# Preparing weights on POOL and ACT, with the first unit's inputs inside the attention and one projection moved to the end

**Profile.** One profiled execution on the slowest core, in us unless ns is written; L12 is line 12 of the kernel. 1 busy time (PEld: TensorE's weight loads), 2 busy tenths in 40 slices (PEclk: granted clock), 3 DMA queues, 4 the chain that ended last, 5 costly groups with the idle time before them and its releaser, 6 DMA issues.

```text
span 583.1 us, 9690 instructions
## 1 busy us (share of the span) xinstructions
PE 533.1 (91%) x3434; PEld 306.6 (53%) x3434; DVE 410.1 (70%) x732; ACT 319.3 (55%) x492; POOL 130.3 (22%) x187
## 2 busy tenths in 40 slices
PE   4999998999998967999999899999899999899567
PEld 3645554445554343457744457744457744467343
DVE  5667776799997484777888647888648789613581
ACT  1259999688896432346633536643536633536442
POOL 3323342224322310000008300008300008300130
PEclk9999999899999797999999999999999999999869
DMA  6997000010000000000000010000010000010001
GB/s 202 365 423 263 20 19 1 6 33 2 1 1 1 1 2 0 1 0 2 1 1 1 19 55 0 0 0 0 18 54 0 0 0 1 18 55 0 1 0 73
DMA packets 11824, 23.89 MB, mean 41 GB/s; under 512 B 1616, under 2 KB 6096, under 8 KB 10256
## 3 DMA queue, kind: packets, MB, share of 16 engines
q1 hardware_dynamic: 11376, 22.68, 10.6%
q10 hardware_dynamic: 416, 0.79, 0.4%
HBM read 19.26 MB, written 4.19 MB: 40 GB/s over the span
## 4 chain that ended last, share of the span: by engine, by line
PE 42%; issue 38%; DVE 7%; POOL 7%; ACT 5%; DMA 1%; DVEq 0%; POOLq 0%; ACTq 0%
PE ps L379 7%; PE ps L394 6%; POOL reg L348 5%; PE ps L614 5%; PE ps L581 4%; PE ps L412 4%; PE ps L591 4%; ACT scratch4k L731 3%; PE ps L433 2%; PE ps L551 2%; PE ps L457 1%; ACT reg L684 1%; POOL rstd L275 1%; DVE reg L1155 1%; PE ps L445 1%
## 5 line engine op out<-in xcount | busy, mean ns | idle before, releaser
L551 PE MATMUL ps<-wst 128*128 128x512 bf16 x512 | 116.5, 386 | 1.9 <-DVE su L1007 1.2
L895 DVE TENSOR_REDUCE reg<-ps 128x8 f32<-128x1024 f32 x64 | 77.9, 1222 | 31.9 <-PE ps L394 31.6
L348 POOL TENSOR_TENSOR reg<-reg,z_sc 128x1024 f32<-128x1024 f32 x27 | 58.4, 2197 | 137.4 <-DVE z_sc L1066 137.4
L551 PEld LDWEIGHTS ps<-wst 128*128 128x128 bf16 x512 | 49.6, 99 | 63.6 <-issue 5.1
L772 ACT ACTIVATE wst<-wst 128x512 f32<-128x512 f32 x64 | 40.3, 630 | 77.1 <-DVE wst L1023 77.1
L676 ACT ACTIVATE reg<-ps 128x1024 f32<-128x1024 f32 x64 | 65.8, 1030 | 28.7 <-PE ps L400 26.6
L394 PE MATMUL ps<-reg 32*128 32x256 f32 x512 | 77.7, 445 | 1.9 <-ACT reg L698 1.4
L379 PE MATMUL ps<-reg 32*128 32x512 f32 x256 | 76.8, 689 | 0.0
L581 PEld LDWEIGHTS ps<-had_f,wst 128*128 128x128 f32 x512 | 64.7, 192 | 17.5 <-issue 15.3
L581 PE MATMUL ps<-had_f,wst 128*128 128x128 f32 x512 | 67.0, 275 | 1.3 <-DVE wst L1028 1.3
L591 PE MATMUL ps<-reg,had_f 128*128 128x512 f32 x128 | 66.1, 599 | 0.0
(11 more groups left out here) (124 smaller groups left out, 741.9 us busy)
## 6 DMA issues: line engine op xcount, KB each, us to landing
wst<-in_w SPq DMA_DIRECT2D x12, 1024.0 KB, 16.9
out<-x_all SPq DMA_DIRECT2D x16, 256.0 KB, 2.0
x_all<-in_x SPq DMA_DIRECT2D x3, 1024.0 KB, 17.2
reg<-in_k_t SPq DMA_DIRECT2D x32, 32.0 KB, 2.0
reg<-in_v SPq DMA_DIRECT2D x4, 256.0 KB, 2.7
x_all<-in_x ACTq DMA_DIRECT2D x1, 512.0 KB, 4.5
x_all<-in_x ACTq DMA_DIRECT2D x1, 256.0 KB, 3.7
x_all<-in_x SPq DMA_DIRECT2D x1, 256.0 KB, 3.5
```

The lines of the kernel that those rows point to most:

```text
L348: pool.tensor_tensor(z, z, sc, ALU.mult).then_inc(sem("z_scaled"), 1)
L551: last = pe.matmul(ps[:, banks[ob % n], :], tern_gu[:, m, j, P * ob:P * ob + P], q1_t[:, j, :], start=(j == 0), stop=(j == NJ - 1))
L895: dve.tensor_reduce(neg_max[n % 2][:, g:g + 2, i:i + 2, :].rearrange("p g i a -> p i g a"), ps[:, row_banks(QUARTERS * n + k):row_banks(QU ...
```

**Timings so far.**

| What | Value |
|---|---|
| median time | 585.99 us |
| profiled execution: time, span | 584.94 us, 583.1 us |
| PE busy | 533.1 us, 91% |
| DVE busy | 410.1 us, 70% |
| ACT busy | 319.3 us, 55% |
| POOL busy | 130.3 us, 22% |
| mean granted clock of PE | 0.97 |

**Task.**

```python
def act_quant(x):
    scale = 127.0 / jnp.clip(jnp.max(jnp.abs(x), axis=-1, keepdims=True), EPS)
    return jnp.clip(jnp.round(x * scale), -128.0, 127.0) / scale

def weight_quant(w):
    scale = jnp.clip(jnp.mean(jnp.abs(w)), EPS)
    return jnp.clip(jnp.round(w / scale), -1.0, 1.0) * scale

def h_bitlinear(x, w):
    return jnp.einsum('bsh,oh->bso', act_quant(fwht(x)), weight_quant(w))

# w_gate, w_up: (2048, 512); w_down: (512, 2048)
x = x + jnp.tanh(g_xattn[0]) * attention(layernorm(x), ctx, ctx)
y = layernorm(x)
gate, up = h_bitlinear(y, w_gate), h_bitlinear(y, w_up)
x = x + jnp.tanh(g_ffn[0]) * h_bitlinear(jax.nn.silu(gate) * up, w_down)
```

**Change tried.** The down weights are loaded after the attention into the space that it leaves, and are summed, shifted and signed during the first unit's gate and up. All ternary weights are made in one way: POOL computes `w * w_inv + MAGIC` in halves of a chunk (1,024 columns), and ACT takes the sign of the difference to MAGIC. The sums of the gate and up weights are shared by ACT and DVE in steps 0 to 5. POOL normalises the queries, and the first unit's inputs up to two stages of their Hadamard transform (`front_rest`, steps 5 to 8). The row maxima are taken one PSUM bank at a time, and PE waits bank by bank. The first unit's inputs run inside steps 14 to 16. Unit 2's projection is moved behind the last transform, into the last unit's chain, and DVE and ACT do the last unit's scaling without POOL.

```diff
-        LAST_DVE, LAST_ACT, LAST_POOL = (0, 3, 5), (1, 7), (2, 4, 6)
+        LAST_DVE, LAST_ACT = (0, 2, 4, 5, 7), (1, 3, 6)
+        KEPT_OUT = {0: 1, 2: 2, 5: 3}
+        ABS_DVE = {b: (3 * b,) for b in range(5)}
+        ABS_ACT = {**{b: (3 * b + 1, 3 * b + 2) for b in range(5)}, 5: (15,)}
+        TERNARY = {7: (0, 1, 2), 8: (3, 4, 5), 9: (6, 7), 10: (8, 9), 11: (10, 11), 12: (12, 13), 13: (14, 15)}
+        MIDDLE = 6
+        FRONTS = {5: 0, 6: 1, 7: 2, 8: 3}
...
 # SyncE
-            for c in range(NCH):
+            for c in range(NGU):
                 sp.dma_start(w_chunk(c), w[:, c * CH:c * CH + CH]).then_inc(sem(f"w_in{c}"), 16)
...
+            sp.wait_ge(sem("pv_done"), 2 * NB)
+            for c in range(NGU, NCH):
+                sp.dma_start(w_chunk(c), w[:, c * CH:c * CH + CH]).then_inc(sem(f"w_in{c}"), 16)
...
 # POOL
+            def shift_weights(h):
+                m = h // 8
+                if h == 0 or h == 2 * NGU:
+                    pool.wait_ge(sem("inv_done"), 1 + h // (2 * NGU))
+                pool.tensor_scalar(w_half(h), w_half(h), w_inv[:, m:m + 1], MAGIC, ALU.mult, ALU.add
+                                   ).then_inc(sem("shifted"), 1)
...
+            def step(b):
                 split_max(b + 1)
+                for h in TERNARY.get(b, ()):
+                    shift_weights(h)
                 add_attention(b - 1, 0)
+                rsqrt_q(b + 4)
+                normalise_q(b + 4)
                 add_attention(b - 1, 1)
...
+                if b in FRONTS:
+                    front_rest(FRONTS[b])
...
             attention(step)
+            for h in range(2 * NGU, 2 * NCH):
+                shift_weights(h)
...
 # PE
-                    reach(pe, sem("max_done"), r if r >= LEAD else r - 2)
-                    for g in range(2):
-                        for m, i in enumerate(other):
+                    past = r - 1 if r >= LEAD else r - 3
+                    for m, i in enumerate(other):
+                        reach(pe, sem("max_done"), 2 * past + 1 + m)
+                        for g in range(2):
...
-                    last.then_inc(sem("rows_done"), 1)
+                        last.then_inc(sem("rows_done"), 1)
...
+                    if first and ob == 10:
+                        down_sum()
...
             pe.wait_ge(sem("exp_done"), QUARTERS * NB)
-            for tb in range(1, UB):
-                first_had(Index(None, tb), FIRST_BANKS[tb % 2])
-                if tb + 1 < UB:
-                    first_turn(Index(None, tb + 1), xn_first[tb + 1])
-                second_turn(Index(None, tb - 1), tb - 1)
-            second_turn(Index(None, UB - 1), UB - 1)
...
+            pe.wait_ge(sem("signed"), 2 * NGU)
+            gate_up(Index(None, 0), first=True)
+            pe.wait_ge(sem("signed"), 2 * NCH)
...
+            transform(kept_u, last_u)
+            gate_up(last_u, kept_u)
...
+            transform(last_u, None, RING)
+            down(kept_u, 0, q2_kept)
...
             pe.transpose(ps[0:NG, 4, 0:P], mz[:, :], ident_f[:, :]).then_inc(sem("c_t1"), 1)
+            down(kept_u, 1, q2_kept)
             chain_back(last_u)
+            down(kept_u, 2, q2_kept)
+            down(kept_u, 3, q2_kept)
             project_last(last_u)
...
 # ACT
             for ob in range(NC):
                 silu(Index(None, 0), ob)
+                if 1 <= ob <= 8:
+                    absolute(2 * NGU + ob - 1)
+                if ob >= 12:
+                    sign(2 * NGU + ob - 12)
+            for h in range(2 * NGU + 4, 2 * NCH):
+                sign(h)
...
 # DVE
-                dve.tensor_reduce(neg_max[n % 2][:, g:g + 2, i:i + 2, :].rearrange("p g i a -> p i g a"),
-                                  ps[:, row_banks(QUARTERS * n + k):row_banks(QUARTERS * n + k) + 2, :].rearrange(
-                                      "p i (g a t) -> p i g a t", g=2, a=2),
-                                  AX_X, ALU.max, negate=True).then_inc(sem("max_done"), 1)
+                for m in range(2):
+                    dve.wait_ge(sem("rows_done"), 2 * r + m + 1)
+                    dve.tensor_reduce(neg_max[n % 2][:, g:g + 2, i + m, :],
+                                      ps[:, row_banks(r) + m, :].rearrange("p (g a t) -> p g a t", g=2, a=2),
+                                      AX_X, ALU.max, negate=True).then_inc(sem("max_done"), 1)
...
-                if weights == "ternary":
-                    lower(b - 7)
+                for h in ABS_DVE.get(b, ()):
+                    absolute(h)
...
                 maximum(b + 2, 2)
-                if weights == "ternary":
-                    upper(b - 7)
```

More of the change, by code:

```diff
@@ L122, in flamingo_block @@
         sel_of = carve(2)
+        m8_first = carve(UB * T8).rearrange("p (b t) -> p b t", b=UB)
         assert at[0] <= 16384
-        xn_first = [wst[:, 12288 + 512 * i:12800 + 512 * i] for i in range(UB)]
+        xn_first = [wst[:, 17408 + 512 * i:17920 + 512 * i] for i in range(UB)]
         X = wst[:, 12288:20480].rearrange("p (g c t) -> p g c t", g=NG, c=NC)
@@ L192, in flamingo_block, with attention @@
         block = ctx.enter_context(nc.Block())
-        def attention(step, middle=None):
+        def attention(step):
             for b in range(17):
-                step(b, "sums" if 1 <= b <= 6 else "ternary" if 7 <= b <= 12 else None)
-                if b == 6 and middle:
-                    middle()
+                step(b)
         def exists(n):
@@ L330, in _ @@
-            for n in range(3):
-                rsqrt_q(n)
+                if b in FRONTS:
+                    front_rest(FRONTS[b])
+            rsqrt_q(0)
+            normalise_q(0)
+            rsqrt_q(1)
+            normalise_q(1)
             place_values(0)
+            rsqrt_q(2)
+            normalise_q(2)
             split_max(0)
             rsqrt_q(3)
+            normalise_q(3)
             attention(step)
+            for h in range(2 * NGU, 2 * NCH):
+                shift_weights(h)
@@ L340, in rsqrt4, with scale @@
                           "f_ve", "f_rs", 2)
-            def scale(u, pieces=range(8)):
+            def scale(u):
                 reach(pool, sem("c_sc"), u.times(1, 1))
-                for p in pieces:
+                for p in range(8):
                     z = Z[:, 8 * p:8 * p + 8, :]
@@ L443, in turn_max @@
                     pe.wait_ge(sem("qt_done"), n + 2)
+                if n == MIDDLE + 1:
+                    pe.wait_ge(sem("abs_act"), 11)
+                    pe.wait_ge(sem("abs_dve"), 5)
+                    pe.matmul(T_BANK[:, 256:256 + 2 * NGU], ones_f[:, :], part[:, 0:2 * NGU], start=True, stop=True)
                 for g in range(G):
@@ L458, in turn_queries, with early_turn, early_had, early_second @@
                 last.then_inc(sem("tq_done"), 1)
-            def step(b, weights):
+            def early_turn(tb):
+                if tb == 0:
+                    pe.wait_ge(sem("const_in"), 16 * 5)
+                    pe.wait_ge(sem("max_done"), 2 * QUARTERS * NB)
+                pe.wait_ge(sem("f_b2"), 2 * tb + 2)
+                reach(pe, sem("f_xt"), tb)
+                reach(pe, sem("f_sg"), tb - 1)
+                for j in range(NJ):
+                    last = pe.transpose(ps[:, 0, P * j:P * j + P], xn_first[tb][:, P * j:P * j + P], ident_f[:, :])
+                last.then_inc(sem("f_t1"), 1)
+            def early_had(tb):
+                pe.wait_ge(sem("f_xt"), tb + 1)
+                reach(pe, sem("f_qf"), tb)
+                for j in range(NJ):
+                    last = pe.matmul(ps[:, 1, P * j:P * j + P], xn_t[:, P * j:P * j + P], had_f[:, :], start=True, stop=True)
+                last.then_inc(sem("f_h"), 1)
+            def early_second(tb):
+                pe.wait_ge(sem("f_qb"), tb + 1)
+                pe.wait_ge(sem("f_xt"), min(tb + 2, UB))
+                pe.wait_ge(sem("f_dg"), 2 * tb + 2)
+                for j in range(NJ):
+                    pe.transpose(ps[:, 0, 64 * j:64 * j + 64].bitcast(BF16), q_b[:, P * j:P * j + P], ident_b[:, :])
+                pe.matmul(ps[:, 0, 256:256 + P], ones_f[:, :], diag[:, :], start=True, stop=True).then_inc(sem("f_t2"), 1)
+            def early_groups():
+                pe.wait_ge(sem("f_dg"), 2 * UB)
+                for tb in range(UB):
+                    last = pe.matmul(ps[0:NG, G_PLACE, 0:T8], gm[:, (UB - 1 - tb) * (P // T8):(UB - 1 - tb) * (P // T8) + NG],
+                                     m8_first[:, tb, :], start=(tb == 0), stop=(tb == UB - 1))
+                last.then_inc(sem("gm_done"), 1)
+            def step(b):
                 quarter(b, 0)
                 turn_out(b - 1, 0)
+                if b == 16:
+                    early_second(2)
+                    early_had(3)
                 weigh(b - 1, 1)
+                if b == 15:
+                    early_second(0)
+                    early_had(1)
                 quarter(b, 1)
                 turn_out(b - 1, 1)
+                if b == 14:
```

(142 more changed lines are left out.)

217 lines of the change are left out of this document (129 added, 88 removed).

**Outcome.** The edit saved 3.7% of the run time.

The kernel after takes 563.50 us (median of 4 runs, 563.32 to 568.54), against 585.65 us before (median of 4): a ratio of 0.963, with a 95% interval of 0.957 to 0.970. The profiled execution of it spans 561.5 us.

The account below looks back on a forecast made before the run. Bounds: PE nearly throughout the attention, a serial chain before the first gate and up, and the tail. Terms -4 -4 +3 -12 -3 +3 +1.5 -13 +3 = -25.5 give 560 us, range 546 to 576.

Parts of the forecast that it names:

- the attention: Attention steps: about 4 us from the stall awaiting 24 weight sums, another 4 from DVE freed of ternary weights.
- the projection gives 13 us and costs 3 in the tail: Unit 2's projection, before the last transform, fills tail holes: 13 us gained, 3 lost as DVE takes POOL's scaling share.
- the gap gives 12 us: Between the attention's last transposes and the first gate matmul: nearly all of 14.6 us goes, taken as 12 us.
- a faster start of the gate and up 3 more: First unit's gate and up, 30.64 us, starts at a slow pace after the gap: 3 us gained.
- the inputs inside the last steps cost 3 us: Attention steps 14 to 16: the first unit's inputs, moved there, give 3 us back.
- the down weights inside the gate and up cost 3 us behind it and 1.5 us within: First gate and up: eight POOL shifts of 1.2 us end about 3 us after the matmuls; ACT's added work costs 1.5.
- strongest way to be slower: Attention: POOL shifts cost 2.197 us, delaying maxima and first transform by 10 us; 594 us; slower by over 1%: 0.06.

**Why the prediction was right, and which term of it failed.**

The forecast was 560 us with a range of 546 to 576; measured were 563.5 us. Direction, size and the two main terms held. One term, the attention, was wrong by nearly all of its amount, and part of the agreement of the total is luck: in the profiles, 2.9 us of the gain lie in the uneven start of the attention, for which the forecast had no term.

**The main cause.** The time was won by taking two blocks of work off the serial chain. The first is the projection of the third unit, which stood between the last gate and up and the last transform: with it alone put back there, the stretch from the first transform to the last grew by 14.6 us (247.73 to 262.34 us) and the tail, from the last transform to the end, shrank by 2.5 us, so the move is worth about 12 us. The second is the making of the first unit's inputs behind the attention: in the change the gap from the last transposes of the attention to the first gate matmul fell from 14.62 to 3.26 us. With all of that work put behind the attention the gap was 24.3 us and the kernel took 581.16 us, 17.7 us more than the changed one.

**Forecast: the projection gives 13 us and costs 3 in the tail, since DVE takes POOL's share of the last scaling.** The sizes were right, 14.6 and 2.5 us by the run with the projection put back; the reason for the 3 was not. Against the kernel before, the tail grew by only 0.3 us (66.10 to 66.44), because the tail of that run, without the moved products but with DVE and ACT scaling alone, was itself 2.1 us shorter than before (63.98). PE's clock differs too: the granted clock was 1.00 (2.4 GHz) in the tail of the changed kernel, and 0.50 (1.2 GHz) from 550 to 560 us with the projection put back, where the first 16 matmuls of the last projection took 5.43 us instead of about 3.6. So some of what the products cost may have come back that way; this was not separated.

**Forecast: the gap gives 12 us, and a faster start of the gate and up 3 more.** Right for the changed kernel: 11.4 us, and 2.7 us (30.64 to 27.94). The second is not a firm gain. With the normalising of the queries on DVE, and with the subtraction left out on POOL, the first 80 of these matmuls took 19.11 us, where the same 80 took 17.21 us in the changed kernel; the mean granted clock from 185 to 215 us was 0.94 in both, against 1.00.

**Forecast: the inputs inside the last steps cost 3 us.** From the last transposes of the split maxima (one group of transposes per attention step) to the last of the attention it took 16.3 us before (194.07 to 210.41) and 19.2 us after (190.96 to 210.18), so 2.9 us. This agreement depends on the cut: from the transposes one step earlier it took 29.8 us before (from 180.60) and 29.3 us after (from 180.88). With all of the inputs behind the attention, the attention ended 7.2 us earlier than in the changed kernel.

**Forecast: the down weights inside the gate and up cost 3 us behind it and 1.5 us within.** It was 6.4 us, and all of it behind. Nothing was lost within. Behind it PE waited 5.96 us instead of 1.31, 4.7 us more, although the shift's estimate held (1.2 us estimated, 1.12 us measured) and the shifts ended 1.2 us behind the matmuls: ACT's last five signs, 5.29 us in a row, came behind the gate and up, where the sum had only the shifts. PE then ran at a granted clock of 0.50, which cost another 1.7 us (16 matmuls in 3.77 us instead of 2.05) and had no term either.

**Forecast: the attention gives 8 us (4 from the stall while the sums of the weights are awaited, 4 from the freed DVE). This is the step that failed.** Compared from the third to the last transposes of the split maxima, so that the uneven start is left out, it took 148.9 us before (45.18 to 194.07) and 148.7 us after (42.26 to 190.96). The step with the stall fell from 15.4 to 12.3 us and the last two together from 24.3 to 20.4 us. But the five steps behind the stall, in which DVE had been full, took 62.5 us instead of 56.9, and the step ahead of the stall 11.7 us instead of 10.4.

The forecast priced POOL's shifts and left the other work that the change moves to POOL without a price. Normalising the queries costs 2.53 us per step there, where DVE took 0.71 us. In each of the two longest steps (15.3 us) POOL spent 3.3 us on shifts, 2.5 to 2.6 us on that, and 5.0 us on the first unit's inputs. From 109 to 139 us it was busy for 28.34 of 30 us, and PE waited up to 4.87 us for the split maxima. With the subtraction left out, so that normalising took 1.16 us (0.70 us for the first unit's inputs), the two longest steps took 12.3 and 12.5 us and the stretch 139.3 us, so the dear form of normalising cost 9.4 us. With the operation for the queries on DVE they took 12.7 and 13.0 us, and the stretch 142.1 us. An undisturbed step is 10.3 us; the rest of POOL's work still holds these two up.

That 139.3 us are 9.6 us less than before, close to the 8 forecast, is in part luck. Of the 9.6 us, 4.6 came from the step with the stall, only 1.2 from the five steps behind it, and 3.9 from the last two, for which the forecast had no gain. There the kernel before waited 1.79 us for DVE and then ran at a granted clock of 0.50 from 190 to 196 us; in the changed kernel the clock was 1.00 in its last steps.

**The forecast's strongest way to be slower** was that POOL outlasts the attention steps and delays the split maxima, because a shift costs 2.197 us. POOL did outlast them, but a shift cost 1.12 us: it was the shifts, the queries' normalising and the first unit's inputs together that filled it, for five steps, not for all that make weights. This cost the attention's gain and not the whole.

Two statements of the Trainium skill bear on this price. The Trainium skill, page "GPSIMD Engine Reference", section "4.1 Engine selection", says that operations with one input run roughly at line rate on POOL. The trace agrees for multiply and add (0.70 us for 512 columns, where DVE took 0.55 us to normalise as many in the kernel before), and not for subtract and multiply (2.00 to 2.08 us). The same page of the Trainium skill, section "7. Performance pitfalls for Q7 kernels", says that reading with a stride of more than 8 bytes costs about half as much again. The queries are read with a stride, the first unit's inputs are not: 1.16 against 0.70 us in one form and 2.53 against 2.08 us in the other. So the direction agrees, but the addition was the same 0.46 us in both, two thirds of the cheap form and a fifth of the dear one.

Left open: what the maxima taken bank by bank, the sums shared with DVE, and the last scaling without POOL are worth by themselves was not tried.

**What to carry to other kernels.**

Work that stands alone between two stages can be worth most of its length when it is moved into a stage whose limit is another engine: here the projection, 15.2 us long, was worth about 12 us, and the gap of 14.6 us fell by 11.4, together more than the 22 us of the whole change. When an operation is handed to an idle engine, price that operation, on that engine, in its form, and sum the engine's time per step: an engine that was at 30% can become the limit of the steps in which the new work falls together. On POOL, write a normalisation as multiply and add, with minus the mean times the scale prepared beforehand (a form that was timed here only with another addend).

**What the runs showed of the hardware that was not expected.**

- On POOL, a tensor-scalar operation of 512 float columns took 2.08 us as subtract-multiply with two operands from memory, 2.00 us with the constant 0.0 subtracted, and 0.70 us as multiply-add. A second operand from memory added only 0.07 us (1.16 to 1.23 us, strided).
- DVE did the strided subtract-multiply of the same shape in 0.71 us, POOL in 2.53 us: a factor of 3.6.
- The granted clock of PE has two levels, 1.2 and 2.4 GHz (0.50 and 1.00 in the rows). In the two kernels with a shorter attention (queries normalised on DVE; subtraction left out) it fell to 0.50 for some 3 us at the start of the first gate and up, which gave 1.9 us back: with the subtraction left out, 35.79 against 33.89 us up to the first transform. What PE did ahead of it was much the same as in the changed kernel, which kept 1.00: with the queries on DVE it was busy for 1.14, 1.50 and 0.99 of 2 us from 202 to 208 us, in the changed kernel for 1.14, 1.47 and 1.02 from 206 to 212 us. Why the one fell and the other did not is open.
- Near the start, PE can be at half pace in rows whose granted clock says 1.00. With the same attention code, 8 matmuls of one kind took 1.94 us at 33.00 us in the kernel with the projection put back, and 1.07 us at 31.07 us in the changed kernel. PE was busy throughout there (4.00 of 4 us in every row from 24 to 40 us in the former), so in these two traces its pace made the start uneven.
